# First attention of a vision tower: both images of a pair in one score product, sums by columns of ones

## What was changed

Queries and keys of the two images of a pair lie in opposite halves of the 128 partitions, four heads of 16 to a half, with zeros in the half of the other image (GpSimd writes the zeros). One product over 128 rows then gives the scores of both images for four heads, against four masked copies of the keys. So queries and keys are evicted into blocks by image parity, in more and smaller instructions, and the masked copies are spread over VectorE, ScalarE and GpSimd. The position terms are made in groups of four heads, and the third group in another arrangement. In the loop the values carry three columns of ones, so the value product gives the sums of the exponentials too; VectorE normalises the product instead of the probabilities, and a second pair of transposes turns it.

```diff
-        cmat = ax[:, 0:T * HALF_C].rearrange("p (i h j) -> p i h j", i=T, j=T)
-        kt1 = ax[0:HALF, T * HALF_C:T * HALF_C + 2 * TOK].rearrange("p (m t b) -> p m t b", m=2, t=T)
-        v0 = T * HALF_C + 2 * TOK
+        ke = aqk[:, 0:6 * TOK].rearrange("p (g e n j) -> p g e n j", g=GQ, e=4, n=PAIRS)
+        cA = ax[:, 0:T * GC].rearrange("p (i c) -> p i c", i=T)
+        cB = ax[:, T * GC:T * GC + T // 2 * GC].rearrange("p (i c) -> p i c", i=T // 2)
+        v0 = T * GC + T // 2 * GC
+        qd = ax[:, v0:v0 + GQ * TOK].rearrange("p (g b t) -> p g b t", g=GQ, t=T)
+        v0 += GQ * TOK
+        kd = [a[:, o:o + TOK].rearrange("p (b t) -> p b t", t=T) for a, o in ((ax, v0), (ann, 0), (arg, 0))]
...
+        VC = GW + H3
+        ptr = arg[:, 0:8 * 2 * T].rearrange("p (s k c) -> p s k c", s=2, k=4)
+        o0 = 8 * 2 * T
+        vbd = arg[:, o0:o0 + 32 * VC].rearrange("p (s n k c) -> p s n k c", s=2, n=4, k=4)
+        vbf = arg[:, o0:o0 + 32 * VC].rearrange("p (n c) -> p n c", c=VC)
...
+        def images(blocks, r, i):
+            return blocks[64 * r:64 * r + 64, r::2, GRID * i:GRID * i + GRID].rearrange("p b (s j) -> p s j b", s=2)
+        def unit_out(u, h, r):
+            return bank[64 * h:64 * h + 64, 2 * (u % 3):2 * (u % 3) + 2, 0:HC].rearrange("p s (j b r) -> p s j b r", j=TPR, r=2)[:, :, :, :, r]
+        def keys_of(g, r, c):
+            return kd[g][64 * r:64 * r + 64, r::2, 18 * c:18 * c + 18]
...
-            for i in range(0, T, 4):
-                sp.wait_ge(c_ready, i // 2 + 2)
+            for g in range(GRID):
+                i = GRID * g
+                sp.wait_ge(c_ready, 3 * g + 2)
                 for m in range(2):
-                    sp.dma_start(cd[:, i:i + 4, m * HALF_C:(m + 1) * HALF_C],
-                                 ax[64 * m:64 * m + 64, i * HALF_C:(i + 4) * HALF_C].rearrange("p (i c) -> p i c", i=4)
-                                 ).then_inc(c_out, 16)
+                    sp.dma_start(cd[:, i:i + GRID, m * GC:(m + 1) * GC], cA[64 * m:64 * m + 64, i:i + GRID, :]).then_inc(c_out, 16)
...
             def load_c(g):
                 if g >= 2:
                     sp.wait_ge(s_sum, 2 * g - 2)
-                for ib in range(2):
-                    sp.dma_start(cring[64 * ib:64 * ib + T, g % 2, :, :],
-                                 cd[4 * g + ib:4 * g + ib + 3:2, :, :].rearrange("n i c -> i n c")
-                                 ).then_inc(c_in[g % 2], 16)
+                sp.dma_start(cring[0:2 * T, g % 2, :, :],
+                             cd[4 * g:4 * g + 4, :, :].rearrange("(n b) i c -> (b i) n c", b=2)).then_inc(c_in[g % 2], 16)
...
-                        pe.matmul(bank[0:HALF, 2 * (u % 3) + h, 0:HC], watp[:, which, h, m * HALF:(m + 1) * HALF],
+                        pe.matmul(bank[:, 2 * (u % 3) + h, 0:HC], wqk[:, which, h, m * P:(m + 1) * P],
...
-            def positions(src, side, t, b, c0):
-                for m in range(2):
-                    mm = pe.matmul(bank[64 * m:64 * m + 64, b, c0:c0 + HALF_C].rearrange("p (h w) -> p h w", w=T),
-                                   src[:, m, t, :], bdt[:, side, m, :, T - 1 - t:2 * T - 1 - t], start=True, stop=True)
+            def p2c_taken(u):
+                pe.wait_ge(p2c_dve if u % 2 else p2c_act, u // 2 + 1)
+            def low(src, side, t, b, c0):
+                for g in range(2):
+                    mm = pe.matmul(bank[64 * g:64 * g + 64, b, c0:c0 + GC].rearrange("p (h w) -> p h w", w=T),
+                                   src[g][:, :, t], bdt[:, side, g, :, T - 1 - t:2 * T - 1 - t], start=True, stop=True)
                 return mm
...
+                if x < 2:
+                    for jj in range(3):
+                        mm = low(kd, 1, GRID * s + 3 * x + jj, u % 6, jj * GC)
+                else:
+                    for jj in range(GRID):
+                        t = GRID * s + jj
+                        for r in range(2):
+                            mm = pe.matmul(bank[64 * r:64 * r + 64, u % 6, jj * GC // 2:(jj + 1) * GC // 2].rearrange("p (h w) -> p h w", h=4),
+                                           kd[2][:, :, t], bdt[:, 1, 2, :, T - 1 - t + r:2 * T - 1 - t:2], start=True, stop=True)
...
             def scores(n):
                 if n >= 2:
                     pe.wait_ge(s_sum, n - 1)
-                for m in range(2):
-                    for ib in range(2):
-                        for g in range(GQ):
-                            mm = pe.matmul(bank[64 * ib:64 * ib + T, GQ * (n % 2) + g, m * 2 * T:(m + 1) * 2 * T],
-                                           qt[32 * g:32 * g + 32, m, :, 2 * n + ib],
-                                           ke[32 * g:32 * g + 32, m, :, :, 2 * n + ib], start=True, stop=True)
+                for g in range(GQ):
+                    mm = pe.matmul(bank[0:2 * T, n % 2, g * GC:(g + 1) * GC].rearrange("p (e j) -> p e j", e=4),
+                                   qd[:, g, 2 * n:2 * n + 2, :].rearrange("p b t -> p (b t)"), ke[:, g, :, n, :], start=True, stop=True)
                 mm.then_inc(s_ps, 1)
...
             def turn(n):
-                if n:
-                    pe.wait_ge(pt_sb, n)
-                keep_clock(1, 6)
-                pe.wait_ge(s_nrm, n + 1)
+                if n >= 2:
+                    pe.wait_ge(pt_sb, n - 1)
+                pe.wait_ge(s_exp, n + 1)
                 for k in range(4):
-                    mm = pe.transpose(bank[0:H3 * T, 6, k * P:(k + 1) * P],
-                                      sring[:, n % NR, k * H3 * T:(k + 1) * H3 * T], ident)
+                    mm = pe.transpose(bank[0:H3 * T, 2 + n % 2, k * 2 * T:(k + 1) * 2 * T],
+                                      sring[0:2 * T, n % NR, k * H3 * T:(k + 1) * H3 * T], ident[0:2 * T, 0:2 * T])
                 mm.then_inc(pt_ps, 1)
             def blend(n):
                 pe.wait_ge(pt_sb, n + 1)
                 pe.wait_ge(v_in[n // 2 % 2], 48 * (n // 4 + 1))
-                if n:
-                    pe.wait_ge(o_sb, n)
-                for ib in range(2):
-                    for k in range(4):
-                        r0, m = 64 * (k % 2), k // 2
-                        mm = pe.matmul(bank[r0:r0 + GW, 7, (2 * m + ib) * T:(2 * m + ib + 1) * T],
-                                       vbd[:, n // 2 % 2, 2 * (n % 2) + ib, k * GW:(k + 1) * GW],
-                                       ptr[:, n % 2, k, 64 * ib:64 * ib + T].rearrange("p (i g j) -> p i j g", g=2, j=TPR),
-                                       start=True, stop=True)
+                if n >= 2:
+                    pe.wait_ge(s_nrm, n - 1)
+                for k in range(4):
+                    for ib in range(2):
+                        mm = pe.matmul(bank[64 * ib:64 * ib + T, 6 + n % 2, k * VC:(k + 1) * VC],
+                                       ptr[0:H3 * T, n % 2, k, T * ib:T * ib + T],
+                                       vbd[0:H3 * T, n // 2 % 2, 2 * (n % 2) + ib, k, :], start=True, stop=True)
                 mm.then_inc(o_ps, 1)
+            def o_turn(n):
+                pe.wait_ge(s_nrm, n + 1)
+                if n >= 2:
+                    pe.wait_ge(o_sb, n - 1)
+                for m in range(2):
+                    mm = pe.transpose(bank[0:HALF, 4 + n % 2, m * P:m * P + 100], osb[0:100, n % 2, m * HALF:(m + 1) * HALF],
+                                      ident[0:100, 0:100])
+                mm.then_inc(ot_ps, 1)
             pe.wait_ge(vz_ready, NT)
-            pe.wait_ge(sbank_zero, 3)
-            pe.wait_ge(k_ready, 4 * GRID)
-            pe.wait_ge(c_ready, T // 2)
-            for n in range(PAIRS + 4):
+            pe.wait_ge(k_ready, 12 * GQ)
+            pe.wait_ge(km_ready, 4 * GQ)
+            for n in range(PAIRS + 5):
                 if n < PAIRS:
                     scores(n)
                 if n < 3:
-                    keep_clock((2, 8, 8)[n], 6)
-                if n == 3:
-                    pe.wait_ge(ring_zero, 1)
+                    keep_clock((2, 8, 8)[n], 2)
+                if n == 4:
+                    pe.wait_ge(sbank_zero, 1)
+                if 0 <= n - 4 < PAIRS:
+                    blend(n - 4)
...
+            def q_high(i):
+                u = 4 * i + 1
+                dve.wait_ge(qk_ps, u + 1)
+                for r in range(2):
+                    dve.tensor_scalar(images(qd[:, 2, :, :], r, i), unit_out(u, r, r), colqs[64 * r:64 * r + 64, 1:2], None,
+                                      ALU.add).then_inc(q1_ready, 1)
+            def masked(g, e, r, c):
+                dve.tensor_scalar(ke[64 * r:64 * r + 64, g, e, :, 18 * c:18 * c + 18], keys_of(g, r, c),
+                                  hm4[64 * r:64 * r + 64, e:e + 1], None, ALU.mult).then_inc(k_ready, 1)
+            early = [(g, e, r, 0) for g in range(GQ) for e in range(3) for r in range(2)]
+            late = [(g, e, r, 1) for g in range(GQ) for e in range(2) for r in range(2)]
+            dve.wait_ge(tcent, NT)
```

(202 more changed lines are left out.)

210 lines of the change are left out of this document (122 added, 88 removed).

## What the kernel has to compute

```python
pos_k = (rel_table @ Wpk + bpk)[ids].reshape(Sx, Sx, H, D)
pos_q = (rel_table @ Wpq + bpq)[ids].reshape(Sx, Sx, H, D)
scores = jnp.einsum('bhid,bhjd->bhij', q, k)
scores = scores + jnp.einsum('bhid,ijhd->bhij', q, pos_k)
scores = scores + jnp.einsum('ijhd,bhjd->bhij', pos_q, k)
scores = scores / math.sqrt(D * 3.0)
attn = jax.nn.softmax(scores, axis=-1)
out = jnp.einsum('bhij,bhjd->bhid', attn, v)
out = out.transpose(0, 2, 1, 3).reshape(Bx, Sx, EMB)
return out @ Wo + bo
```

## Where the time went without the edit

| stretch, us from the start | what | TensorE | VectorE | ScalarE | GpSimd busy, us |
|---|---|---|---|---|---|
| 128.00 to 153.40 | queries, keys | 24.57 | 10.86 | 10.97 | 15.15 |
| 153.40 to 167.00 | position terms of keys | 13.60 | 10.83 | 6.73 | 0.00 |
| 167.00 to 182.00 | position terms of queries | 15.00 | 12.16 | 0.00 | 0.00 |
| 182.00 to 197.50 | last stores, loads, values | 13.85 | 7.21 | 0.00 | 0.00 |
| 197.50 to 271.00 | loop over 32 pairs | 71.89 | 69.95 | 51.14 | 65.59 |

### Its profile

The page is one execution under the profiler, slowest core; times in us unless marked ns, Lnnn a source line. Parts: engine busy times, 40 slices in busy tenths (PEclk is TensorE's granted clock), DMA queues, the critical chain, the costliest instruction groups (busy, mean ns, idle before and its releaser), DMA issues.

```text
span 483.3 us, 10094 instructions
## 1 busy us (share of the span) xinstructions
PE 442.1 (91%) x4126; PEld 379.7 (79%) x4126; DVE 328.7 (68%) x778; ACT 178.4 (37%) x330; POOL 174.0 (36%) x192
## 2 busy tenths in 40 slices
PE   2989999999999998999999879997989998999990
PEld 1659999999877776777777668756789887999990
DVE  3996876875355885799999477292559885766441
ACT  2812302201344300277777514574443154223310
POOL 0023123122680000598899432011051256243610
PEclk9998999999999999999999989997699999999997
DMA  8980200000040078534453723572000040000002
GB/s 333 428 348 0 67 24 1 1 0 2 3 146 1 1 197 259 121 66 70 86 92 68 188 82 98 173 127 41 1 3 1 22 124 0 1 26 25 23 28 48
DMA packets 56087, 40.17 MB, mean 83 GB/s; under 512 B 30522, under 2 KB 53578, under 8 KB 55530
## 3 DMA queue, kind: packets, MB, share of 16 engines
q1 hardware_dynamic: 52730, 34.72, 25.3%
q10 hardware_dynamic: 3056, 4.33, 2.6%
q0 software_dynamic: 256, 0.49, 0.4%
HBM read 26.46 MB, written 13.07 MB: 82 GB/s over the span
## 4 chain that ended last, share of the span: by engine, by line
PE 52%; DVE 20%; issue 10%; POOL 6%; DMA 5%; ACT 3%; SPq 1%; POOLq 0%; DVEq 0%; ACTq 0%
PE bank L940 7%; PE bank L653 5%; PE bank L924 5%; PE bank L690 5%; PE bank L610 3%; PE bank L929 3%; PE bank L713 3%; PE bank L741 2%; PE bank L701 2%; PE bank L509 2%; DVE arena_x L1001 2%; PE bank L798 2%; PE bank L616 2%; DVE arena_nn L1012 2%; DVE arena_nn L1014 2%
## 5 line engine op out<-in xcount | busy, mean ns | idle before, releaser
L523 PE MATMUL bank<-arena_qk,arena_x 128*128 128x193 f32 x528 | 91.0, 331 | 4.2 <-DVE arena_x L1006 3.6
L523 PEld LDWEIGHTS bank<-arena_qk,arena_x 128*128 128x128 f32 x528 | 87.7, 192 | 6.1 <-issue 6.1
L1666 POOL TENSOR_TENSOR arena_nn<-arena_nn,st 100x432 f32<-100x432 f32 x32 | 35.5, 1110 | 61.3 <-DVE st L1181 60.8
L940 PE MATMUL bank<-arena_qk,arena_x 128*128 128x192 f32 x216 | 38.6, 330 | 0.0
L1542 ACT ACTIVATE arena_nn<-arena_nn 100x432 f32<-100x432 f32 x32 | 18.2, 569 | 53.1 <-POOL arena_nn L1666 53.1
L940 PEld LDWEIGHTS bank<-arena_qk,arena_x 128*128 128x128 f32 x216 | 34.9, 189 | 2.2 <-issue 2.2
L690 PE MATMUL bank<-arena_qk 32*36 32x72 f32 x768 | 34.0, 403 | 1.3 <-DVE arena_x L1133 1.3
L1641 POOL TENSOR_TENSOR arena_qk<-arena_nn 128x512 f32<-128x512 f32 x6 | 8.0, 1338 | 68.6 <-DVE arena_nn L1014 68.6
L1672 POOL TENSOR_TENSOR arena_nn<-arena_nn,rs 100x432 f32<-100x432 f32 x32 | 32.0, 1001 | 1.4 <-DVE rs L1165 1.1
L1621 ACT ACTIVATE arena_x<-bank,bf1s 128x384 f32<-128x384 f32 x36 | 18.3, 579 | 37.6 <-PE bank L929 37.6
L1163 DVE TENSOR_REDUCE rs<-arena_nn 100x12 f32<-100x432 f32 x32 | 27.8, 868 | 1.2 <-ACT arena_nn L1542 1.2
(11 more groups left out here) (211 smaller groups left out, 941.5 us busy)
## 6 DMA issues: line engine op xcount, KB each, us to landing
arena_x<-in_x SPq DMA_DIRECT2D x3, 1536.0 KB, 19.7
c_scratch<-arena_x SPq DMA_DIRECT2D x18, 216.0 KB, 3.8
arena_nn<-c_scratch SPq DMA_DIRECT2D x32, 121.5 KB
arena_x<-in_x ACTq DMA_DIRECT2D x3, 768.0 KB, 7.7
arena_ht<-in_wtok SPq DMA_DIRECT2D x4, 576.0 KB, 11.3
arena_x<-in_x SPq DMA_DIRECT2D x1, 2304.0 KB, 29.3
chosen_scratch<-arena_nn SPq DMA_DIRECT2D x2, 864.0 KB, 6.7
v_scratch<-arena_x ACTq DMA_DIRECT2D x6, 288.0 KB, 3.8
```

What stands on the lines that cost most here:

```text
L523: mm = pe.matmul(bank[:, b, c0:c0 + D + 1], xs[:, slot(r), c, u, :], vw[:, a, u, c, :], start=(first and c == 0), stop=(last and c == CH - 1))
L940: mm = pe.matmul(bank[:, 6 + n % 2, 0:D], hid[:, i % 3, k, j * P:(j + 1) * P], w2s[:, k, :], start=(k == 0), stop=(k == FF // P - 1))
L1666: pool.tensor_tensor(sv, sv, mx[0:100, n % NR, :].unsqueeze(2).to_broadcast([100, H, T]), ALU.subtract).then_inc(s_sub, 1)
```

## Measured

Slower: a run takes 5.4% more time than it did.

The changed kernel takes 505.72 us (median of 10 runs, 503.25 to 510.68) against 482.33 us before: slower, ratio 1.0544 with the 95% interval [1.0484, 1.0603]. The ratio is that of the fast runs alone, so it is not quite the quotient of these two medians. The profiled execution has a span of 505.1 us, 21.8 us more than before.

A forecast was written before the change was run, and what follows sets the result against it. The prediction took VectorE to bound the loop in place of TensorE, and summed 483.6 - 13 (loop) + 10 (VectorE in the preparation) to about 481 us, 8 times in 10 between 465 and 497.

The forecast's parts named there:

- 60 evictions at 0.4 us fill 24 us, about the present stage: Preparation, queries and keys: ScalarE's 60 scattered evictions of 64x192 at 0.4 us fill 24 us, against the present 25.4 us.
- The way to slower that was named: Preparation: 60 evictions at some 0.75 us take 45 us, delaying positions by 20, about 496 us; slower by over 2%: 0.25.
- VectorE's masks would put 10 us on the path: Preparation: masks and strided copies take 26 us of VectorE instead of about 14, partly overlapped, so 10 us on the path.
- The loop would give 13 us: Loop over 32 pairs of images: each pair 0.4 us shorter, 13 us less in all.
- the 1.9 expected: Loop: about 1.9 us a pair, set by VectorE, in place of 2.34 us set by TensorE.
- the clock-keeping product of the loop: Loop: a product the change drops, counted among TensorE's changes, with no size of its own.
- VectorE would become a limit: Loop: VectorE at about 1.9 us a pair sets the pace, above ScalarE's 1.75 and TensorE's 1.7.
- 1.7 was forecast: Loop: TensorE's time for a pair, estimated from the columns at the pace of the present score records.
- The tail of stores and loads ahead of the loop would stay: End of the preparation, ahead of the loop: the stores and loads stay as they are, no term in the sum.

## Review

### Why the prediction was wrong

The prediction was 481 us, no change beyond 2%, within 465 to 497. Measured were 505.7 us against 482.3 us before.

**The main cause.** The stage that makes queries and keys grew from 29.3 to 53.1 us. ScalarE empties PSUM there in 60 instructions of 64x192 elements whose writes lie 288 bytes apart; each takes 0.60 us, 36.1 us in all. And TensorE finishes three units together, which it can only do when all three pairs of banks are empty, so ScalarE stood still for some 16 us of the stage. Making the units one by one brought the kernel to 492.5 us, writing in runs of six neighbouring tokens to 494.1 us, and both together to 487.3 us, a ratio to the kernel before of 1.0074 [1.0033, 1.0115]. So about 18 of the 23 us between the two medians go back to these two.

**The step that failed: 60 evictions at 0.4 us fill 24 us, about the present stage.** Both halves were wrong. The price was 0.60 us, half as much again as the estimate, for which no row was given; in runs of six tokens the same elements took 0.424 us, and reads made contiguous with the writes left scattered changed nothing (0.601 us), so the difference is the writes. And a stage in which two engines are each about full was taken to last as long as either. With three pairs of banks and groups of three units they worked in turns: with the cheap evictions but the groups left, ScalarE was busy for only 25.4 of the 40.7 us between 128.3 and 169.0 us, and TensorE for 29.2.

The Trainium skill, in "ScalarE: Activation LUTs", section "What ACT_TABLE_LOAD costs", gives about 280 ns + 0.833 ns an element for an ACTIVATE with a bias operand. For 192 elements that is an estimate of 0.44 us; the trace agrees for the runs of six neighbours (0.424), and the scattered writes lie 0.16 above it. The Trainium skill, in "SBUF — State Buffer", section "Door 1: The DMA port swizzle (why `[64,N]` ≈ `[32,N]`)", says that SBUF has lines of 16 bytes and that each access that crosses to a new line pays a penalty. The trace goes the same way: 288 bytes from element to element 0.601 us, six neighbours of 4 bytes 0.424 us. That the lines are the reason is not shown by it, as no run tried other steps.

**The way to slower that was named.** It said that the evictions cost as much per element as a strided copy of the loop, some 0.75 us, 45 us in all, and gave 496 us. Scattered writes were the right mechanism, for half of the loss: the eviction was cheaper than that (0.60), and the turns of the two engines on top were not seen. The price was drawn from a poor measure: 0.645 us was the mean of 32 copies that took 387 to 1032 ns, with a median of 430. And the sum does not come out: at 0.645 us for 144 elements, 192 make 0.86 us and not 0.75, and a delay of 20 us on 481 gives 501 us and not 496.

**VectorE's masks would put 10 us on the path.** They did not: 30 masks took 19.8 us, 0.66 each, and the chain of waits through the position terms of the keys is TensorE's but for one copy of 0.9 us by VectorE. The position terms still became 5.1 us longer, by TensorE: a record (one matmul in the trace) of 72 columns took 59 ns, nearly as long as one of 144 (64 ns), and six tokens took 2.94 us where they had taken 2.22 with records of 216 columns. Over the 36 tokens that is 4.3 us. It is put down to the narrow products into which the third group of heads is split; no run made them wider.

**The loop would give 13 us.** It gave 8.6. The pace was better than forecast, 1.79 us a pair in place of the 1.9 expected (2.34 before), worth 32 x 0.55 = 17.6 us. Of that, 9 us were lost again. Position terms came too late from HBM: with all but the first loads of them left out the loop fell from 70.7 to 65.5 us, though the same loop with its loads took 67.3 to 69.3 us in the traces of four variants that differ in the stage of queries and keys alone, so 2 to 5 us are theirs. And the prediction dropped the clock-keeping product of the loop without a term for the clock, a term put at nothing without a reason: the granted clock of the loop was 0.92 after and 1.00 before. In two places, 11.5 us together, TensorE ran at half its clock, and its products on the chain of waits took an estimated 4 us longer than the same products elsewhere in the loop. The two shares overlap, as the first of these places is missing without the loads. The second, at the loop's end, stands in the traces of all variants of the changed kernel; whether the product that was left out is the reason was not tried, and stays open. That VectorE would become a limit was right (1.78 us a pair); TensorE was as full as VectorE, at 0.74 + 0.50 + 0.31 + 0.25 = 1.80 us, where 1.7 was forecast.

**The tail of stores and loads ahead of the loop would stay.** It did, 13.9 against 14.2 us.

### What to carry to other kernels

When a layout that helps a loop is made by evictions, price those by how their writes lie, and go through the elements so that the innermost ones are neighbours in the destination: here that alone was 11.6 us of a kernel. When two engines share a stage, count the buffers against the group that is finished at once: a group as large as the number of buffers makes them take turns, and the stage lasts longer than either needs, here 53.1 us where ScalarE was busy for 35 and TensorE for 33. And a loop that gets faster needs its loads earlier: the lead of two pairs, 4.7 us before, became 3.6. Before the mean of a group of rows is used as a price, look at its shortest, median and longest duration.

### What the runs showed of the hardware that was not expected

- The order of the elements of one eviction of 64x192 moves it from 0.601 to 0.424 us on ScalarE and from 0.561 to 0.416 us on VectorE, by the writes. Reads from PSUM at every second element cost on ScalarE what reads side by side did (0.601 us both).
- ScalarE's copies of 128x432 behind that stage took 0.684 us before, with writes in pairs of neighbours, and 0.526 and 0.523 us after, with writes in threes and sixes. Their reads differ too, so this only points the same way.
- The loop's copy of 144 columns into places 256 bytes apart fell from a mean of 0.645 to 0.399 us with its writes as they were. In the middle of the loop before, copies of 0.40 and of 1.03 us alternate: the short ones cost what they cost after the change. What held the long ones was not tried, and no run separates the price of these scattered writes.
- In the position terms a record of 72 columns took 59 ns, one of 144 columns 64 ns and one of 216 columns 92 ns.
- Units of products over 128 and then over 64 rows, made one by one, took 1.37 us each, and 1.14 us each in groups of three: 5.5 us over 24 units.
- The granted clock fell to half inside the changed loop, from 292.3 us to its end and, in this execution, from 241 to 244.6 us; six score products then took 1.44 us for 0.74.
